# Attention block of a cross-attention and feed-forward layer: first loads laid out by partition, and the first queries taken tile by tile

## The chip, the cores and the metric

The kernel runs on one core of a Trainium2 chip. The metric is the device time of one execution in microseconds; before the change its median over three runs is 421.85 us (420.49 to 421.92).

## The reference

Eight sequences of 112 tokens (896 in all, width 512) attend to 375 context rows each, with 16 query heads on 4 key heads of width 32, a linear position bias per head and a key mask; then comes a feed-forward part with gated SiLU and ternary weights.

```python
x = x + _L0_xattn_ref(_layernorm(x), ctx_2048, ctx_2048, mask, Wq, Wk, Wv, Wo)
x = x + _L0_ffn_ref(_layernorm(x), w_gate_up, w_proj)
# attention: softmax(Q K^T / sqrt(32) + slope * (key - query), masked) V, then @ Wo
# ffn: silu(gate) * up -> rms_norm -> @ ternary(w_proj)^T; gate, up from ternary(w_gate_up)
```

## The kernel before, in words

It is written by hand for five engines, each with its own list of instructions; semaphores order them. TensorE (PE) takes the matrix products, ScalarE (ACT) copies out of PSUM and takes exponentials, VectorE (DVE) the layer norm, row maxima and weight quantisation, GpSimd (POOL) small powers and the feed-forward weights' loads, and SyncE (SP) the other loads.

The 896 tokens are seven tiles of 128 (`NT`); the queries are computed for a half of the batch (4 sequences, 448 columns) and one of four rows of heads at a time, so there are eight of them, `queries(0)` to `queries(7)`, the first four for the first half of the batch. A query needs the transposed, normalised tokens `xn_t`: tiles 0 to 3 cover the first half, 4 to 6 the rest of the second.

On PE the order is: three warm-up products (L815), `keys(0)` (L718), `values(0)` (L725), seven tiles turned (L826), `queries(0..3)` (L732), then the score rows of sequence 0 in four pieces (`row_products` L741 and `row_biases` L747, whose maxima DVE reads in L488) with `keys(1)`, `values(1)` and `queries(4..7)` between them, and the first piece of sequence 1. Then come the steps, one per sequence. `step(b)` holds the keys and values of sequence b+2, the scores of b (L756, L762), their exponentials (ACT L359), the maxima rows of b+1, the weighted values (L782) and sums (L790), and the means of the weights to quantise (L797). In step 0 there is no sequence before it, so the weighted values of `b - 1` are left out there.

The first score rows wait for `rows_in` (bias rows `k_rows` and `q_rows`, loaded by ACT, L322 and L324) and `bias_in` (the mask as four one-partition rows of 5.9 KB each, issued by SP, L229).

On SP the loads are issued in this order: `wk` (256 KB), `ctx(0)` (750 KB), four tiles of `x` (256 KB each), `wv` (256 KB), three tiles of `x`, `wq` (1024 KB), `ctx(1)`, the mask rows, `ctx(2)`. `wk`, `wv`, `wq`, `wo` and the contexts lie in memory row by row: a partition's data are four pieces of 512, 512, 2048, 2048 and 1500 bytes. ACT issues the identity (64 KB), the mask and `group_mean` (32 KB), then `k_rows` four times (64.5 KB each, on 11 partitions of one strip of 32) and `q_rows` twice (112 KB each). POOL waits for `wq` and `ctx(1)` before it loads feed-forward weights (L264).

Of the kernel before, what the change touches and what calls it, by code (L numbers as in the profile page):

```python
# [12 lines left out]
ALU = mybir.AluOpType  # L13
# [3 lines left out]
P = 128  # L17
# [61 lines left out]
def layer(nc, x, ctx_t, mask, wq, wk, wv, wo, w_gu, w_proj, k_rows, q_rows, ident, group_mean, out):  # L79
    with ExitStack() as stack:  # L80
# [124 lines left out]
        def _(sp):  # L205
            def load_ctx(b):
                sp.dma_start(ctx_sb[:, b % 2, :, :], ctx_t[b].rearrange("(c p) n -> p c n", p=P)).then_inc(ctx_in[b % 2], 16)

# [8 lines left out]

            sp.dma_start(wk_sb[:, :, :], wk.rearrange("(c p) n -> p c n", p=P)).then_inc(wk_in, 16)
# [19 lines left out]
            sp.wait_ge(q_done, 2 * R)  # L238
            sp.dma_start(wqo[:, :, :], wo.rearrange("(c p) n -> p c n", p=P)).then_inc(wo_in, 16)

# [14 lines left out]
        def _(pool):  # L255
# [10 lines left out]

            pool.wait_ge(wq_in, 16)
            pool.wait_ge(ctx_in[1], 16)
            load_weights(0)
# [47 lines left out]
        def _(act):  # L317
            act.dma_start(id_sb[:, :], ident).then_inc(id_in, 16)
            act.dma_start(mask_u8[:, :], mask).then_inc(mask_in, 16)
            act.dma_start(gm_sb[:, :], group_mean).then_inc(gm_in, 16)  # L320
            for g in range(G):
                act.dma_start(k_bias[DH * g + 1:DH * g + AROWS, :], k_rows).then_inc(rows_in, 16)  # L322
            for s in range(2):
                act.dma_start(q_bias[:, s, :], q_rows).then_inc(rows_in, 16)  # L324

# [15 lines left out]

            copy_keys(0, K_FIRST[0])
            copy_values(0, V_FIRST[0])
            for t in range(NT):
# [3 lines left out]
            for n in range(4):  # L348
                copy_queries(n)
            copy_keys(1, K_FIRST[1])  # L350
            copy_values(1, V_FIRST[1])
            for n in range(4, 2 * R):
                copy_queries(n)

# [28 lines left out]
            def step(b):  # L383
                if b + 2 < B:
                    copy_keys(b + 2)
                exp(b, 0, 0, B23)
                exp(b, 0, 1, B67)
                if b:
                    copy_sums(b - 1)
                if b % 2 == 0:  # L390
# [4 lines left out]
                exp(b, 1, 1, B01)  # L395
                if b + 2 < B:
                    copy_values(b + 2)
                copy_means(2 * b, B67)
                copy_means(2 * b + 1, B23)
                exp(b, 2, 0, B67)  # L400
                exp(b, 2, 1, B01)
# [63 lines left out]
        def _(dve):  # L465
            for t in range(NT + 2):
                if t < NT:
                    dve.wait_ge(x_in[t], 16)
                    dve.bn_stats(stats[:, t, :], x_sb[:, t, :]).then_inc(stats_done, 1)
                if 1 <= t <= NT:  # L470
                    dve.wait_ge(stats_done, t)
                    dve.bn_aggr(mv[:, t - 1, :], stats[:, t - 1, :]).then_inc(mv_done, 1)
                if t >= 2:
                    dve.wait_ge(rstd_done, t - 1)
                    dve.tensor_scalar(xn[:, t - 2, :], x_sb[:, t - 2, :], mv[:, t - 2, 0:1], rstd[:, t - 2:t - 1],
                                      ALU.subtract, ALU.mult).then_inc(xn_done, 1)
                if 1 <= t <= NT:
                    dve.wait_ge(mv_done, t)
                    dve.tensor_scalar(rstd[:, t - 1:t], mv[:, t - 1, 1:2], LN_EPS, None, ALU.add).then_inc(var_done, 1)
                if t == 3:  # L480
                    dve.wait_ge(mask_in, 16)
                    dve.tensor_scalar(mask_less[:, :], mask_u8[:, :], -1.0, None, ALU.add).then_inc(mask_ready, 1)
            dve.wait_ge(id_in, 16)
# [87 lines left out]

            maxima(0, 0, B67, B45)
            maxima(0, 1, B23, B67)
            maxima(0, 2, B45, B23)
            maxima(0, 3, B67, B45)
            split_max(0)
            copy_max(0, 2)
            maxima(1, 0, B23, B01)
# [135 lines left out]
        def _(pe):  # L714
# [57 lines left out]
            def weighted_values(b, c):  # L772
                pe.wait_ge(exp_done, score_pairs(b, c, 1))
                if c == 0:
                    pe.wait_ge(v_copied, b + 1)
                    if b:
                        pe.wait_ge(pv_copied, b)
                    else:
                        pe.wait_ge(mx_read, row_pairs(0, 3, 1))
# [40 lines left out]
            pe.wait_ge(id_in, 16)  # L820
            for t in range(NT):
# [7 lines left out]
            pe.wait_ge(xt_copied, NT)  # L829
            for n in range(4):  # L830
                queries(n)
# [4 lines left out]
            pe.wait_ge(q_copied, 1)  # L836
            row_products(0, 0, 0, B67)
            row_products(0, 0, 1, B45)
            row_biases(0, 0, B67, B45)
            keys(1, K_FIRST[1])  # L840
            pe.wait_ge(q_copied, 4)
            row_products(0, 1, 0, B23)
            pe.wait_ge(mx_read, row_pairs(0, 0, 0))
            row_products(0, 1, 1, B67)
            row_biases(0, 1, B23, B67)
            values(1, V_FIRST[1])
            pe.wait_ge(mx_read, row_pairs(0, 0, 1))
            row_products(0, 2, 0, B45)
            pe.wait_ge(mx_read, row_pairs(0, 1, 0))
            row_products(0, 2, 1, B23)  # L850
            row_biases(0, 2, B45, B23)
            pe.wait_ge(k_copied, 2)
            queries(4)
            pe.wait_ge(mx_read, row_pairs(0, 1, 1))
            row_products(0, 3, 0, B67)
            pe.wait_ge(mx_read, row_pairs(0, 2, 0))
            row_products(0, 3, 1, B45)
            row_biases(0, 3, B67, B45)
            pe.wait_ge(v_copied, 2)
            queries(5)  # L860
            pe.wait_ge(id16_ready, 1)
            pe.wait_ge(mx_read, row_pairs(0, 2, 1))
            turn_max(0, 2)
            pe.wait_ge(q_copied, 5)
            queries(6)
            pe.wait_ge(max_copied, 1)
            row_products(1, 0, 0, B23)
            pe.wait_ge(q_copied, 7)
            row_products(1, 0, 1, B01)
            row_biases(1, 0, B23, B01)  # L870
            pe.wait_ge(mx_read, row_pairs(0, 3, 0))
            queries(7)
            pe.wait_ge(gm_in, 16)

            def step(b):
# [6 lines left out]
                score_products(b, 0, 0, B23)  # L882
                if b == 0:
                    pe.wait_ge(q_copied, 2 * R)
                if more:
# [12 lines left out]
                if b:  # L898
                    weighted_values(b - 1, 2)
                    weight_sums(b - 1, 2)  # L900
                pe.wait_ge(mx_read, row_pairs(nxt, 1, 0))
                row_products(nxt, 2, 0, B01)
# [8 lines left out]
                score_biases(b, 1, B23, B01)  # L911
                pe.wait_ge(mx_read, row_pairs(nxt, 2, 1))
                if more:
                    values(b + 2)
# [5 lines left out]
                row_products(nxt, 3, 1, B23)  # L920
                row_biases(nxt, 3, B01, B23)

                if more:
# [202 lines left out]
```

## Time and profile before

| | |
|---|---|
| median of three runs | 421.85 us |
| the profiled execution's own time | 421.55 us |
| its span in the trace | 419.5 us |
| PE busy | 389.9 us (93%) |
| DVE, ACT, POOL busy | 275.4, 164.8, 50.4 us |
| mean granted clock of PE | 0.98 |

Busy time is that of an engine's instructions in the span of one profiled execution; the time of that execution is 2.05 us longer than its span.
### The profile page before, as it was taken

Reading aid. Unit: us, or ns where it says so; the run is one execution under the profiler, and the core shown is the slowest. Engines: PE = TensorE matmul, PEld = TensorE weight load, DVE = VectorE, ACT = ScalarE, POOL = GpSimd, SP = SyncE. Lnnn points to the kernel's source line nnn. Section 1 sums busy time; section 2 is a strip of 40 time slices with the busy share of each in tenths; the row PEclk is TensorE's granted clock in tenths of the full one; section 3 lists DMA queues with packets and bytes.
Section 4 is the critical chain, followed back from the end, with each engine's and each line's share of the span. In section 5 each row is a group of like instructions: output and inputs, shape, how many; then the busy total and the mean of one; then the engine's idle time right before and its main releaser. Section 6 shows DMA issues by size and latency. Waiting matters only on the chain.

```text
span 419.5 us, 5811 instructions
## 1 busy us (share of the span) xinstructions
PE 389.9 (93%) x2304; PEld 188.3 (45%) x2304; DVE 275.4 (66%) x466; ACT 164.8 (39%) x240; POOL 50.4 (12%) x47
## 2 busy tenths in 40 slices
PE   7689998999999998989899969999999999989796
PEld 2544543634454544343333335656544444444242
DVE  0801423387877777786988476678997788879701
ACT  1141113435453545364535343426745255524200
POOL 0320020004050504041411110000000000010000
PEclk9699999799999999999999989999999999999999
DMA  8975049930202020000000000000000000000101
GB/s 214 313 168 111 0 108 228 224 91 2 75 2 75 0 75 2 1 2 1 2 2 0 2 1 1 2 0 2 0 0 2 0 0 2 2 25 26 52 25 50
DMA packets 13190, 19.77 MB, mean 47 GB/s; under 512 B 1727, under 2 KB 9279, under 8 KB 13163
## 3 DMA queue, kind: packets, MB, share of 16 engines
q1 hardware_dynamic: 9212, 12.52, 9.6%
q0 software_dynamic: 3152, 6.29, 8.2%
q10 hardware_dynamic: 799, 0.60, 0.7%
q8 instruction: 18, 0.29, 0.3%
q14 instruction: 9, 0.07, 0.1%
HBM read 23.78 MB, written 1.84 MB: 61 GB/s over the span
## 4 chain that ended last, share of the span: by engine, by line
PE 69%; issue 13%; DVE 11%; DMA 3%; ACT 2%; SPq 1%; POOLq 0%; POOL 0%; DVEq 0%
PE pair L1001 14%; PE pair L725 7%; PE pair L741 6%; PE pair L732 6%; PE pair L756 6%; PE pair L803 6%; PE pair L1027 5%; PE pair L718 4%; PE pair L782 4%; PE pair L790 4%; DVE row_max L488 3%; DMA wv_sb<-wv 3%; PE pair L797 2%; DVE wqo L653 2%; PE pair L762 2%
## 5 line engine op out<-in xcount | busy, mean ns | idle before, releaser
L1001 PE MATMUL pair<-x2t,w_sb 128*128 128x384 f16 (+1 forms) x512 | 101.2, 356 | 3.3 <-DVE x2t L563 3.3
L488 DVE TENSOR_REDUCE row_max<-pair 112x2 f32<-112x750 f32 x64 | 57.1, 935 | 66.5 <-PE pair L747 66.5
L1001 PEld LDWEIGHTS pair<-x2t,w_sb 128*128 128x128 bf16 x512 | 50.4, 99 | 52.5 <-issue 4.1
L359 ACT ACTIVATE e_sb<-pair 125x896 f32<-125x896 f32 x48 | 41.4, 915 | 29.4 <-PE pair L762 29.4
L741 PE MATMUL pair<-k_sb,q_all 32*112 32x375 f32 x256 | 35.4, 514 | 7.0 <-ACT e_sb L359 5.4
L756 PE MATMUL pair<-q_all,k_sb 32*125 32x448 f32 x192 | 38.4, 588 | 2.8 <-DVE row_max L488 2.8
L430 ACT ACTIVATE ffn_f<-pair 128x384 f32<-128x384 f32 (+1 forms) x32 | 17.2, 538 | 44.5 <-PE pair L1001 44.4
L370 ACT ACTIVATE w_scale<-pair 128x1024 bf16<-128x1024 f32 x24 | 24.4, 1018 | 21.7 <-PE pair L797 21.7
L725 PE MATMUL pair<-wv_sb,ctx_sb 128*125 128x128 f32 x192 | 27.9, 312 | 3.7 <-DMA wv_sb<-wv 3.7
L725 PEld LDWEIGHTS pair<-wv_sb,ctx_sb 128*125 128x125 f32 x192 | 26.3, 222 | 8.3 <-DMA wv_sb<-wv 4.3
L732 PE MATMUL pair<-xo_t,wqo 128*128 128x448 f32 x64 | 25.4, 547 | 0.8 <-ACT xo_t L346 0.8
L803 PE MATMUL pair<-wqo,xo_t 128*128 128x512 f32 x56 | 25.5, 598 | 0.0
L286 POOL TENSOR_TENSOR w_hat<-w_hat,w_sb 128x1024 bf16<-128x1024 bf16 x6 | 12.7, 2122 | 104.8 <-DVE row_max L488 104.8
L364 ACT ACTIVATE w2abs<-w_sb 128x1024 bf16<-128x1024 bf16 x24 | 24.5, 1049 | 0.0
L718 PE MATMUL pair<-ctx_sb,wk_sb 128*128 128x375 f32 x64 | 22.2, 489 | 2.1 <-DMA ctx_sb<-ctx_t 2.1
L741 PEld LDWEIGHTS pair<-k_sb,q_all 32*112 32x112 f32 x256 | 12.2, 170 | 25.4 <-ACT e_sb L359 9.6
L510 DVE RECIPROCAL rec<-pair 128x448 f32<-128x448 f32 x8 | 23.6, 2948 | 0.0
L782 PE MATMUL pair<-e_sb,v_sb 125*32 125x448 f32 x192 | 23.0, 551 | 0.0
L790 PE MATMUL pair<-e_sb,ones 125*32 125x448 f32 x192 | 22.4, 539 | 0.0
L756 PEld LDWEIGHTS pair<-q_all,k_sb 32*125 32x125 f32 x192 | 13.5, 183 | 18.3 <-DVE row_max L488 9.0
L1027 PE MATMUL pair<-w_sb,e_sb 128*128 128x512 bf16 x84 | 18.8, 379 | 0.0
L630 DVE TENSOR_TENSOR ffn_f<-ffn_f 128x384 f32<-128x384 f32 (+1 forms) x30 | 18.5, 617 | 0.1
(96 smaller groups left out, 486.5 us busy)
## 6 DMA issues: line engine op xcount, KB each, us to landing
ctx_sb<-ctx_t SPq DMA_DIRECT2D x8, 750.0 KB, 5.1
w_sb<-w_gu POOLq DMA_DIRECT2D x4, 1024.0 KB, 11.2
w_sb<-w_proj POOLq DMA_DIRECT2D x1, 2048.0 KB, 26.2
x_sb<-x SPq DMA_DIRECT2D x7, 256.0 KB, 10.6
out<-wqo SPq DMA_DIRECT2D x7, 256.0 KB, 2.0
wqo<-wq SPq DMA_DIRECT2D x1, 1024.0 KB, 13.0
wqo<-wo SPq DMA_DIRECT2D x1, 1024.0 KB, 15.0
q_bias<-max_sb SPq DMA_DIRECT2D x32, 1.8 KB
```

Source lines behind the costliest of these rows:

```text
L359: act.activation(e_v[:, c, 2 * p:2 * p + 2, :], pair[at][0:KC, :, 0:RS], ACT.Exp).then_inc(exp_done, 1)
L488: dve.tensor_reduce(row_max[:, 2 * p:2 * p + 2, r], pair[at][0:S, :, 0:NKEY], AX_X, ALU.max) \
L718: last = pe.matmul(bank[at][:, 0:NKEY], wk_sb[:, c, :], ctx_sb[:, b % 2, c, :], start=(c == 0), stop=(c == KD - 1))
L725: last = pe.matmul(bank[at][0:KC, k * P:(k + 1) * P], ctx_sb[:, b % 2, c, k * KC:(k + 1) * KC], wv_sb[:, c, :], start=(c == 0), stop=(c == ...
L732: last = pe.matmul(bank[Q_BANK[n]][:, 0:HALF], wqo[:, c, r * P:(r + 1) * P], xn_t[:, c, half * HALF:(half + 1) * HALF], start=(c == 0), st ...
L741: pe.matmul(pair[at][0:S, k, 0:NKEY], q_all[strip, b, r * S:(r + 1) * S], k_sb[strip, b % 3, :], start=True, stop=False)
L756: pe.matmul(pair[at][0:KC, k, 0:RS], k_sb[strip, b % 3, c * KC:(c + 1) * KC], q_all[strip, b, :], start=True, stop=False)
L782: pe.matmul(bank[PV][to, 0:RS], v_sb[0:KC, b % 3, c, to], e_v[:, c, g, :], start=(c == 0), stop=(c == NC - 1))
L790: last = pe.matmul(bank[DEN][to, 0:RS], ones[0:KC, 0:DH], e_v[:, c, g, :], start=(c == 0), stop=(c == NC - 1))
L803: last = pe.matmul(bank[OUT_BANK[t]][:, :], o_t[:, r, t * P:(t + 1) * P], wqo[:, r, :], start=(r == 0), stop=(r == R - 1))
L1001: last = pe.matmul(bank[to][:, 0:cols], w_gu_v[:, j, c, col:col + P], x2t[:, part, c, at:at + cols], start=(c == 0 and part == 0), stop=(c ...
L1027: last = pe.matmul(bank[PROJ_BANK[t]][:, :], of(half, c)[:, i * P:(i + 1) * P], w_pr_v[:, c, :], start=(c == 0 and part == 0), stop=(c == ...
```

## The change

The host lays `wk`, `wv`, `wq`, `wo` and the contexts out by partition, so that a partition's data are one piece (2048 bytes for `wk` and `wv`, 8192 for `wq` and `wo`, 6000 for a context); the bytes are the same. SP issues `wv` before the tiles of `x` and `wq` before tiles 4 to 6. ACT issues `k_rows` and `q_rows` after its copy of `keys(0)`. DVE makes the mask rows first and normalises tiles 0 to 3, then 4 to 6. PE turns four tiles, takes two queries and begins with the score rows; tiles 4 to 6 and `queries(2)` to `queries(4)` come between the rows, and `queries(5)` to `queries(7)` within step 0. POOL waits for the last tile of `x` too before its first weight load.

```diff
-        Q_BANK = (0, 1, 2, 3, 0, 1, 0, 6)
+        Q_BANK = (0, 1, 0, 1, 4, 5, 4, 5)
...
-                sp.dma_start(ctx_sb[:, b % 2, :, :], ctx_t[b].rearrange("(c p) n -> p c n", p=P)).then_inc(ctx_in[b % 2], 16)
+                sp.dma_start(ctx_sb[:, b % 2, :, :], ctx_t[b].rearrange("p (c n) -> p c n", c=KD)).then_inc(ctx_in[b % 2], 16)
...
             load_ctx(0)
+            sp.dma_start(wv_sb[:, :, :], wv.rearrange("p (c n) -> p c n", c=KD)).then_inc(wv_in, 16)
             for t in range(4):
                 load_x(t)
-            sp.dma_start(wv_sb[:, :, :], wv.rearrange("(c p) n -> p c n", p=P)).then_inc(wv_in, 16)
+            sp.dma_start(wqo[:, :, :], wq.rearrange("p (c n) -> p c n", c=KD)).then_inc(wq_in, 16)
             for t in range(4, NT):
                 load_x(t)
-            sp.dma_start(wqo[:, :, :], wq.rearrange("(c p) n -> p c n", p=P)).then_inc(wq_in, 16)
             load_ctx(1)
...
             pool.wait_ge(wq_in, 16)
+            pool.wait_ge(x_in[NT - 1], 16)
             pool.wait_ge(ctx_in[1], 16)
...
+            copy_keys(0, K_FIRST[0])
+            for g in range(G):
+                act.dma_start(k_bias[DH * g + 1:DH * g + AROWS, :], k_rows).then_inc(rows_in, 16)
+            for s in range(2):
+                act.dma_start(q_bias[:, s, :], q_rows).then_inc(rows_in, 16)
+            copy_values(0, V_FIRST[0])
+            for t in range(4):
+                turned(t)
...
+            dve.wait_ge(mask_in, 16)
+            dve.tensor_scalar(mask_less[:, :], mask_u8[:, :], -1.0, None, ALU.add).then_inc(mask_ready, 1)
+            normalised(0, 3)
+            normalised(4, NT - 1)
...
+            def first_rows(r):
+                pe.wait_ge(q_copied, r + 1)
+                if r:
+                    pe.wait_ge(mx_read, row_pairs(0, r - 1, 0))
+                row_products(0, r, 0, B67)
+                if r:
+                    pe.wait_ge(mx_read, row_pairs(0, r - 1, 1))
+                row_products(0, r, 1, B23)
+                row_biases(0, r, B67, B23)
+            for t in range(4):
+                turn(t)
+            pe.wait_ge(wq_in, 16)
+            pe.wait_ge(xt_copied, 4)
+            queries(0)
+            queries(1)
+            pe.wait_ge(rows_in, 16 * (G + 2))
+            pe.wait_ge(bias_in, 16 * G)
+            pe.wait_ge(v_copied, 1)
+            first_rows(0)
...
+            turn_max(0, 5)
             pe.wait_ge(k_copied, 2)
+            pe.wait_ge(v_copied, 2)
             row_products(1, 0, 0, B23)
             row_products(1, 0, 1, B01)
             row_biases(1, 0, B23, B01)
+            queries(4)
```

PE from the turned tiles on, before (`xo_t` is `xn_t`, `e_sb` holds the normalised tokens, `pair` is PSUM):

```order
L826 MATMUL pair<-id_sb,e_sb 128x128 x28
L732 MATMUL pair<-xo_t,wqo 128x448 x16
L741 MATMUL pair<-k_sb,q_all 112x375 x4
L747 MATMUL pair<-k_bias,q_bias 112x375 x4
L718 MATMUL pair<-ctx_sb,wk_sb 128x375 x4
```

and now:

```order
L842 MATMUL pair<-id_sb,e_sb 128x128 x16
L747 MATMUL pair<-xo_t,wqo 128x448 x8
L756 MATMUL pair<-k_sb,q_all 112x375 x4
L762 MATMUL pair<-k_bias,q_bias 112x375 x4
L747 MATMUL pair<-xo_t,wqo 128x448 x4
L842 MATMUL pair<-id_sb,e_sb 128x128 x8
L756 MATMUL pair<-k_sb,q_all 112x375 x4
L762 MATMUL pair<-k_bias,q_bias 112x375 x4
L747 MATMUL pair<-xo_t,wqo 128x448 x4
L842 MATMUL pair<-id_sb,e_sb 128x128 x4
```

Twelve of the 28 transposes and all but two of the first queries now come behind the first score rows. PE in step 0, from the first score rows of sequence 1 to the values of sequence 2, before:

```order
L741 MATMUL pair<-k_sb,q_all 112x375 x4
L747 MATMUL pair<-k_bias,q_bias 112x375 x4
...
L756 MATMUL pair<-q_all,k_sb 125x448 x4
L762 MATMUL pair<-q_bias,k_bias 125x448 x4
L725 MATMUL pair<-wv_sb,ctx_sb 125x128 x12
```

and now, up to the last query (the two lines left out in each are rows like the first two):

```order
L762 MATMUL pair<-k_bias,q_bias 112x375 x4
L747 MATMUL pair<-xo_t,wqo 128x448 x4
...
L771 MATMUL pair<-q_all,k_sb 125x448 x4
L777 MATMUL pair<-q_bias,k_bias 125x448 x4
L747 MATMUL pair<-xo_t,wqo 128x448 x4
L740 MATMUL pair<-wv_sb,ctx_sb 125x128 x12
...
L747 MATMUL pair<-xo_t,wqo 128x448 x4
```

Three groups of four query products (`xo_t,wqo`) stand in the step: behind the first score rows, ahead of the values and behind the last score rows. ACT from its DMA issues on, before:

```order
L322 DMA k_bias<-k_rows 11x3000 x4
L324 DMA q_bias<-q_rows 128x448 x2
L328 ACT_TABLE_LOAD
L328 ACTIVATE k_sb<-pair 128x375
L332 ACTIVATE v_sb<-pair 125x384
L346 ACTIVATE xo_t<-pair 128x4x128 x7
L338 ACTIVATE q_all<-pair 128x4x112 x4
```

and now:

```order
L325 ACT_TABLE_LOAD
L325 ACTIVATE k_sb<-pair 128x375
L346 DMA k_bias<-k_rows 11x3000 x4
L348 DMA q_bias<-q_rows 128x448 x2
L329 ACTIVATE v_sb<-pair 125x384
L341 ACTIVATE xo_t<-pair 128x4x128 x4
L335 ACTIVATE q_all<-pair 128x4x112 x3
L341 ACTIVATE xo_t<-pair 128x4x128 x2
L335 ACTIVATE q_all<-pair 128x4x112
L341 ACTIVATE xo_t<-pair 128x4x128
```

The six issues of `k_bias` and `q_bias` rows stand between the copy of the keys and that of the values, and tiles and queries alternate.

## Rows read from the trace of the kernel before

**Rows 1.** Windows: stages; columns stretch, length, busy us by engine (x), PEclk, DMA share, GB/s.

```profile
0.00:25.80 25.80, 17.33 (x66) 10.56 (x67) 9.41 (x30) 6.08 (x10) 5.25 (x15) 0.87 0.85 245
25.80:62.10 36.30, 36.27 (x158) 18.57 (x159) 9.48 (x13) 4.78 (x9) 3.29 (x4) 1.00 0.41 85
62.10:86.80 24.70, 22.75 (x154) 11.92 (x152) 8.48 (x14) 10.63 (x13) 0.00 (x0) 0.86 1.05 207
86.80:108.90 22.10, 20.98 (x171) 9.95 (x169) 16.98 (x24) 10.63 (x13) 5.37 (x3) 1.00 0.11 36
```

**Rows 2.** Timeline of PE, 0 to 26 us; columns start, length, what, idle before and releaser.

```profile
1.03 5.33 PE L815 MATMUL pair<-ones 128*32 128x512 f32 x6 [1.03 <-POOL ones L257]
8.44 2.76 PE L718 MATMUL pair<-ctx_sb,wk_sb 128*128 128x375 f32 x8 [2.08 <-DMA ctx_sb<-ctx_t]
14.88 5.49 PE L725 MATMUL pair<-wv_sb,ctx_sb 128*125 128x128 f32 x24 [3.68 <-DMA wv_sb<-wv]
20.16 1.11 PE L826 MATMUL pair<-id_sb,e_sb 128*128 128x128 f32 x8
...
25.82 12.27 PE L732 MATMUL pair<-xo_t,wqo 128*128 128x448 f32 x32 [0.78 <-ACT xo_t L346]
```

**Rows 3.** DMA view: issues by tile, KB each, median us from issue to landing.

```profile
k_bias<-mask_less SPq DMA_DIRECT2D x4, 5.9 KB, 5.1
```

**Rows 4.** Windows: three stretches of the first loads.

```profile
3.00:6.50 3.50, 3.36 (x4) 0.35 (x2) 0.00 (x0) 0.89 (x1) 0.00 (x0) 1.00 1.06 351
6.50:11.50 5.00, 2.76 (x8) 1.44 (x8) 0.62 (x1) 0.65 (x2) 0.00 (x0) 1.00 1.07 211
11.50:19.50 8.00, 4.62 (x21) 4.62 (x22) 7.34 (x26) 0.22 (x1) 2.77 (x5) 0.62 1.06 366
```

**Rows 5.** Timeline of ACT, DMA issues and copies of tiles.

```profile
2.30 2.26 ACTq L322 DMA_DIRECT2D k_bias<-k_rows  x4
4.59 0.99 ACTq L324 DMA_DIRECT2D q_bias<-q_rows  x2
...
20.86 1.08 ACT L346 ACTIVATE xo_t<-pair 128x512 f32<-128x512 f32 x2
```

**Rows 6.** Timeline of DVE, first token tile.

```profile
10.88 0.69 DVE L469 BATCH_NORM_STATS2 stats<-x_sb 128x6 f32<-128x512 f32 x1 [10.88 <-DMA x_sb<-x]
...
13.86 0.55 DVE L475 TENSOR_SCALAR e_sb<-x_sb,mv,rstd 128x512 f32<-128x512 f32 x1
```

**Rows 7.** Timeline of POOL: first weight load.

```profile
24.86 1.64 POOL L264 DMA_DIRECT2D w_sb<-w_gu  x2 [3.40 <-DMA ctx_sb<-ctx_t]
```

**Rows 8.** Timeline of PE between first queries and step 0.

```profile
42.72 2.88 PE L725 MATMUL pair<-wv_sb,ctx_sb 128*125 128x128 f32 x24
45.54 0.90 PE L741 MATMUL pair<-k_sb,q_all 32*112 32x375 f32 x8
...
46.53 3.27 PE L732 MATMUL pair<-xo_t,wqo 128*128 128x448 f32 x8
49.73 0.90 PE L741 MATMUL pair<-k_sb,q_all 32*112 32x375 f32 x8
```

**Rows 9.** Timeline of PE in step 0 and step 1.

```profile
67.48 0.57 PE L741 MATMUL pair<-k_sb,q_all 32*112 32x375 f32 x2 [0.83 <-ACT e_sb L359]
...
73.67 5.14 PE L725 MATMUL pair<-wv_sb,ctx_sb 128*125 128x128 f32 x24
...
93.20 0.96 PE L782 MATMUL pair<-e_sb,v_sb 125*32 125x448 f32 x8
...
94.84 0.90 PE L741 MATMUL pair<-k_sb,q_all 32*112 32x375 f32 x8
```

**Rows 10.** Windows: TensorE clock around its two falls.

```profile
6.70:13.50 6.80, 2.76 (x8) 1.44 (x8) 1.96 (x5) 0.67 (x2) 0.24 (x1) 1.00 1.07 246
66.40:71.60 5.20, 3.25 (x34) 1.23 (x28) 2.88 (x4) 3.61 (x4) 0.00 (x0) 0.99 1.06 240
71.60:78.50 6.90, 6.90 (x31) 5.46 (x32) 0.70 (x1) 1.73 (x2) 0.00 (x0) 0.51 1.14 242
```

More of the change, by code:

```diff
@@ L320, in _ @@
             act.dma_start(gm_sb[:, :], group_mean).then_inc(gm_in, 16)
[L321 to L324, printed above, removed]
             def copy_keys(b, at=7):
@@ L340, in copy_queries, with turned @@
                     .then_inc(q_copied, 1)
-            copy_keys(0, K_FIRST[0])
-            copy_values(0, V_FIRST[0])
-            for t in range(NT):
+            def turned(t):
                 act.wait_ge(xt_done, t + 1)
@@ L347, in _ @@
                                ACT.Copy).then_inc(xt_copied, 1)
-            for n in range(4):
-                copy_queries(n)
+            copy_keys(0, K_FIRST[0])
[6 more added lines that the diff above has]
+                turned(t)
+            copy_queries(0)
+            copy_queries(1)
+            copy_queries(2)
+            turned(4)
+            turned(5)
+            copy_queries(3)
+            turned(6)
             copy_keys(1, K_FIRST[1])
             copy_values(1, V_FIRST[1])
-            for n in range(4, 2 * R):
-                copy_queries(n)
+            copy_queries(4)
             def exp(b, c, p, at):
@@ L389, in step @@
                     copy_sums(b - 1)
+                else:
+                    copy_queries(5)
                 if b % 2 == 0:
@@ L395, in step @@
                 exp(b, 1, 1, B01)
+                if b == 0:
+                    copy_queries(6)
                 if b + 2 < B:
                     copy_values(b + 2)
+                if b == 0:
+                    copy_queries(7)
                 copy_means(2 * b, B67)
@@ L465, in _, with normalised @@
         def _(dve):
[L466 to L482, printed above, removed]
+            def normalised(first, last):
+                for t in range(first, last + 3):
+                    if t <= last:
+                        dve.wait_ge(x_in[t], 16)
+                        dve.bn_stats(stats[:, t, :], x_sb[:, t, :]).then_inc(stats_done, 1)
+                    if first + 1 <= t <= last + 1:
+                        dve.wait_ge(stats_done, t)
+                        dve.bn_aggr(mv[:, t - 1, :], stats[:, t - 1, :]).then_inc(mv_done, 1)
+                    if t >= first + 2:
+                        dve.wait_ge(rstd_done, t - 1)
+                        dve.tensor_scalar(xn[:, t - 2, :], x_sb[:, t - 2, :], mv[:, t - 2, 0:1], rstd[:, t - 2:t - 1],
+                                          ALU.subtract, ALU.mult).then_inc(xn_done, 1)
+                    if first + 1 <= t <= last + 1:
+                        dve.wait_ge(mv_done, t)
+                        dve.tensor_scalar(rstd[:, t - 1:t], mv[:, t - 1, 1:2], LN_EPS, None, ALU.add).then_inc(var_done, 1)
+            dve.wait_ge(mask_in, 16)
+            dve.tensor_scalar(mask_less[:, :], mask_u8[:, :], -1.0, None, ALU.add).then_inc(mask_ready, 1)
+            normalised(0, 3)
+            normalised(4, NT - 1)
             dve.wait_ge(id_in, 16)
@@ L570, in maxima @@
                     read_max(b, r, p, at[p])
[L572 to L575, printed above, removed]
+            for r in range(R):
+                maxima(0, r, B67, B23)
             split_max(0)
-            copy_max(0, 2)
+            copy_max(0, 5)
             maxima(1, 0, B23, B01)
@@ L778, in weighted_values @@
                     else:
[L779 removed]
+                        pe.wait_ge(q_copied, 2 * R)
                 for g in range(G):
@@ L820, in _, with turn @@
             pe.wait_ge(id_in, 16)
-            for t in range(NT):
+            def turn(t):
                 pe.wait_ge(xn_done, t + 1)
@@ L900, in step @@
                     weight_sums(b - 1, 2)
+                else:
+                    pe.wait_ge(max_copied, 1)
+                    queries(5)
                 pe.wait_ge(mx_read, row_pairs(nxt, 1, 0))
@@ L912, in step @@
                 pe.wait_ge(mx_read, row_pairs(nxt, 2, 1))
+                if b == 0:
+                    pe.wait_ge(q_copied, 5)
+                    queries(6)
                 if more:
@@ L921, in step @@
                 row_biases(nxt, 3, B01, B23)
+                if b == 0:
+                    pe.wait_ge(q_copied, 6)
+                    queries(7)
                 if more:
```

62 lines of the change are left out of this document (20 added, 42 removed).

## The prediction

> **What bounds the kernel now.** I read the profile by stages first [rows 1]. PE is the bound: from its first query (25.8 us) to step 0 (62.1 us) it is busy 36.27 of 36.3 us at full clock. What can be won lies on both sides of that. Ahead of it PE is busy 17.33 of 25.8 us, with a mean clock of 0.87. Behind it, step 0 takes 24.7 us at a clock of 0.86 although it holds less than step 1, which takes 22.1 us at 1.00 and carries the weighted values of the sequence before.
>
> The timeline of PE says why the beginning is slow [rows 2]: keys wait for the context (8.44), values for `wv` (14.88, after 3.68 us of waiting), and because PE was busy only 2.76 of 6.8 us in that stretch, the clock then stands at half while the values run [rows 2, 10]: 5.49 us. Seven tiles are turned before the first query. In step 0 the clock falls again, after 5.2 us in which PE was busy 3.25 us with narrow products; for the next 6.9 us it is at 0.51 [rows 10], and the values cost 5.14 us [rows 9].
>
> The loads are the second thing to read [rows 4]: 351 GB/s until 6.5 us, 211 from 6.5 to 11.5, 366 from there. The slow stretch is the one in which the bias rows `k_rows` (11 partitions each), issued from 2.30 us [rows 5], come through the same engines.
>
> **The change part by part.** PE's products stay the same in number; I follow PE through the new order.
>
> 1. *To the first query.* `wk`, `ctx(0)`, identity and `group_mean` are 1102 KB. Counted from 3.0 us at 351 GB/s (343 KB per us) they are in at 6.2; `k_rows` is no longer among them. The warm-up ends at 6.36 [rows 2], so keys run 6.4 to 9.15 (2.76) instead of from 8.44. `wv` is next in the queue (0.75 us, so 6.95): values follow without a gap, until 12.0, if at full clock (2.88 us, as later [rows 8]). Bounded above by the 5.49 us at half clock; I take full clock, since PE is then busy nearly without a break from 1.0 us.
>  The four tiles of `x` (1024 KB, 3.0 us) are in from 7.7 to 9.95. In the trace the first normalised tile is ready 3.53 us after its statistics began, 0.57 us of it waiting for a tile that now is there [rows 6]; so 10.7, and one every 1.27 us: the fourth at 14.5.
>  ACT, though, is new on this path. Behind its copy of the keys (half a us, to 9.75) now stand six DMA issues, 2.26 + 0.99 us [rows 5], that lay in its idle time before. Their cover is gone: the copy of the values waits until 13.0, and the first tile's copy until 13.5. At 0.54 us a copy [rows 5] and 0.56 us a tile on PE [rows 2] (the third tile waits for the first copy) the fourth copy ends at 15.85. Normalising alone would give about the same. The first query starts at 15.95, if `wq` is there: behind `x` it needs 2.9 us, so 12.9, or 15 if all of it falls into a stretch at 211 GB/s. **25.8 becomes 15.95.**
>
> 2. *From there to step 0.* Five queries instead of eight: two at 3.07 (12.27 / 4) and three at 3.20 (start to start) [rows 2, 8], 15.7 us. Five groups of score rows at 0.99, 4.95; `keys(1)` 2.76 and `values(1)` 2.82; three tiles 1.65; and a new wait of 0.6 us for ACT's copy of `values(1)`, a copy and some hundredths, since the rows of sequence 1 now come right behind it (the small transpose lies beside it) [rows 2, 5, 8]. Sum 28.5 us, against 36.3. DVE's maxima (1.8 us for a group) lie beside the queries between the groups. Tiles 4 to 6 are needed from about 26 us; three tiles of `x` behind `wq` land by 18 at the latest of the rates, and 1.27 us each after that is covered.
>  The open price here is the **mask rows**. They are needed at 22.1, after two queries; before they were needed at 38. SP issues them behind `ctx(1)`, and the 5.9 KB took 5.1 us to land [rows 3]; `ctx(1)` itself was seen by POOL at 24.86 [rows 7]. Below: behind `x` come 1024 + 768 + 750 KB and 482 KB of bias rows; 5 us at 211 GB/s and the rest at 366 put the end at 20.5, no wait. Above: the same count for the kernel before gives 20.4 where the trace has 24.86, so 4.4 us of lag, and 2.8 us of wait. The bytes ahead are the same in both, so I take a value nearer the row: the mask at 24.1, **2.0 us of wait**. **36.3 becomes 30.5.**
>  The Trainium skill ("DMA: Bandwidth & Descriptors", section "Queues, rings and completion order") says that a DMA's increments land only after every earlier write of that engine, across its queues. [...]
>
> 3. *Step 0.* Step 1 without its weighted values (93.20 to 94.84, 1.64 us [rows 9]) is 22.1 - 1.6 = 20.5 us: that is step 0 at full clock. Three queries add 9.6, and 0.1 the wait for the last query's copy ahead of the first weighted values. **24.7 becomes 30.1**, for three queries moved in: without them it would be 20.5, so 4.2 us of the low clock and of waits go. The wait for the exponential (0.83 us) stays: it stands ahead of the first query [rows 9].
>
> Sum: 86.8 (25.8 + 36.3 + 24.7) becomes 15.95 + 30.5 + 30.1 = 76.55, a gain of 10.25 us. From step 1 on nothing is changed, but `wo` and the later contexts in larger pieces, which are loaded a step or more ahead; the feed-forward weights start a few us earlier. So the profiled execution's 421.55 us become **411.3 us**. Its time is 0.3 us under the median of the runs, which is less than they spread.
>
> **The rivals.**
>
> *No wait for the mask.* If the lag does not come back, since `k_rows` now hits the loads later and fewer pieces have to be issued, the mask is there at 22 and the time is 409.3. For it: the lower count above. Against it: 24.86.
>
> *The clock falls once more.* From 13.1 to 15.9 us PE waits for ACT for about 1.7 us, and at 22 for the mask. In the trace the clock fell after 2.76 of 6.8 us busy, and in step 0 after 3.25 of 5.2 [rows 10]. One such fall, 6.8 us at half clock, costs 3.4 us among queries: 414.7. Against it: the transposes and queries fill the array, as the products ahead of the fall in step 0 did not, and among the turned tiles PE waited too, 0.78 us ahead of the first query alone [rows 2], without a fall.
>  The Trainium skill ("TensorE: Matmul & The Clock Gate", Part 1) ties the low clock to an idle PE. By that rule short waits would not bring it and this rival falls away; the fall in step 0, with PE busy for 3.25 of 5.2 us, differs, and the measurement decides.
>
> *The layout brings nothing.* The context lands at 8.4 as now, because what set it was not the pieces or `k_rows`. Keys, values and tiles then come 2.0 us later, the first query at 18. Up to 2.0 us of that fall into the wait for the mask: 411.3 to 413.3, and 412.3 in the middle.
>
> *Slower: large pieces move at the rate of the slow stretch.* `k_rows` are pieces of 6000 bytes, and while they moved the rate was 211 GB/s [rows 4]. If it was their size and not the few partitions, contexts (6000) and `wq` (8192) move at 206 KB per us as well: all 5406 KB take 26.2 us, with 3.0 and the lag of 4.4 the mask is there at 33.6, and the first score rows wait 9.5 us more than forecast. The clock falls in that wait, 3.4 us: 424.2. It is slower than now as soon as the mask lands after about 31 us with a fall of the clock. Against it: `k_rows` writes 11 partitions at a time where the new pieces write all 128, and the tiles of `x`, pieces of 2048 bytes, ran at the low rate beside it and at 366 GB/s after it.
>
> **How the numbers follow.** Forecast 0.44, no wait 0.26, the clock 0.15, the layout 0.10, slower 0.04, something else 0.01. The range takes the first four with their bounds: below, no wait (409.3) less the spread of the runs (1.4), so 407.8; above, the clock (414.7) and 0.8 us if the mask takes its upper bound, so 415.5. Measurement tells changes over 0.5% (2.1 us) from none. Only the slow rival gives a time at or over 419.5; I put half of that and what is left beside it at no change: faster 0.94, same 0.03, slower 0.03.
>
> **What would show it.** Right: keys at 6.4, values directly behind at 2.9 us, the first query near 16, ACT's copy of the values late behind its issues; a wait on PE ahead of the first score rows, ended by the mask rows; clock 1.00 throughout step 0, and step 0 about 30 us. Wrong: keys still at 8.4; a clock of 0.5 between 13 and 30 us; the first query waiting for `wq`; a rate near 211 GB/s outside the few us of `k_rows`.

## The result, and the profile after

The changed kernel takes 410.83 us (median of four runs, 410.23 to 411.14) against 421.49 us (420.49 to 421.92) for the kernel before beside it: a ratio of 0.9749 [0.9726, 0.9771]. The profiled execution took 410.23 us with a span of 408.1 us and a mean clock of 0.996 (before 421.55, 419.5 and 0.98). By stages, with the marks of the prediction:

| | before | forecast | after |
|---|---|---|---|
| first query starts | 25.8 | 15.95 | 15.39 |
| from there to step 0 | 36.3 | 30.5 | 29.66 |
| step 0 | 24.7 | 30.1 | 30.07 |
| step 1 starts | 86.8 | 76.55 | 75.12 |

So 11.7 us are won when step 1 starts, and 11.4 of them reach the end of the span. The windows of the profile after, at these marks (columns as in [rows 1]):

```profile
0.00:15.40 15.40, 12.70 (x55) 6.81 (x55) 7.04 (x21) 4.43 (x7) 2.67 (x10) 1.00 0.90 311
15.40:45.05 29.65, 27.79 (x146) 15.35 (x146) 12.14 (x22) 4.62 (x9) 3.57 (x6) 1.00 0.66 128
45.05:75.12 30.07, 28.60 (x177) 13.98 (x177) 8.47 (x14) 12.16 (x16) 2.31 (x3) 1.00 0.96 199
75.12:97.26 22.14, 20.86 (x170) 9.95 (x170) 16.98 (x24) 10.63 (x13) 5.37 (x3) 1.00 0.11 37
```

The clock column is 1.00 in all four, where [rows 1] has 0.87 and 0.86 in the first and third. Step 1 is as long as before (22.14 against 22.10), so all that changed lies ahead of it. PE's timeline after, from the warm-up to step 0 (beside [rows 2, 8, 9]):

```profile
1.03 5.18 PE L830 MATMUL pair<-ones 128*32 128x512 f32 x6 [1.03 <-POOL ones L257]
6.15 2.79 PE L733 MATMUL pair<-ctx_sb,wk_sb 128*128 128x375 f32 x8
8.78 2.78 PE L740 MATMUL pair<-wv_sb,ctx_sb 128*125 128x128 f32 x24
11.40 1.04 PE L842 MATMUL pair<-id_sb,e_sb 128*128 128x128 f32 x8
12.95 0.63 PE L842 MATMUL pair<-id_sb,e_sb 128*128 128x128 f32 x4 [0.51 <-ACT xo_t L341]
13.96 0.66 PE L842 MATMUL pair<-id_sb,e_sb 128*128 128x128 f32 x4 [0.38 <-DVE e_sb L490]
15.39 6.25 PE L747 MATMUL pair<-xo_t,wqo 128*128 128x448 f32 x16 [0.78 <-ACT xo_t L341]
22.98 0.90 PE L756 MATMUL pair<-k_sb,q_all 32*112 32x375 f32 x8 [1.34 <-DMA q_bias<-q_rows]
...
50.36 0.57 PE L756 MATMUL pair<-k_sb,q_all 32*112 32x375 f32 x2 [0.84 <-ACT e_sb L367]
...
60.88 2.78 PE L740 MATMUL pair<-wv_sb,ctx_sb 128*125 128x128 f32 x24
```

Keys follow the warm-up, values follow the keys at half their former time (2.78 against 5.49 us), and the values of step 0 take 2.78 us where they took 5.14 [rows 9]. Two waits stand where there were none: 0.38 us for the fourth normalised tile, and 1.34 us ahead of the first score rows, which the trace puts down to `q_rows`. ACT's timeline after, beside [rows 5]:

```profile
8.98 0.48 ACT L325 ACTIVATE k_sb<-pair 128x375 f32<-128x375 f32 x1 [5.41 <-PE pair L733]
8.98 1.92 ACTq L346 DMA_DIRECT2D k_bias<-k_rows  x4
10.94 0.84 ACTq L348 DMA_DIRECT2D q_bias<-q_rows  x2
11.83 0.49 ACT L329 ACTIVATE v_sb<-pair 125x384 f32<-125x384 f32 x1 [2.36 <-PE pair L740]
12.21 1.08 ACT L341 ACTIVATE xo_t<-pair 128x512 f32<-128x512 f32 x2
```

The six issues begin with the copy of the keys, not behind it, and take 2.76 us: the copy of the values starts at 11.83, 0.27 us after PE ends them (8.78 + 2.78). The loads, as windows of three stretches (beside [rows 4]):

```profile
3.00:6.50 3.50, 3.50 (x5) 0.65 (x4) 0.18 (x1) 0.56 (x1) 0.00 (x0) 1.00 1.04 395
6.50:13.00 6.50, 5.99 (x41) 4.82 (x40) 4.88 (x15) 1.66 (x4) 1.91 (x4) 1.00 1.04 403
13.00:22.00 9.00, 7.48 (x24) 3.71 (x24) 4.63 (x14) 2.36 (x5) 3.61 (x6) 1.00 1.08 186
```

The slow stretch is still there and has moved behind the issues of `k_rows`. The mask rows lie in it, as the DMA view after says (median time from issue to landing at the end; 5.1 us in [rows 3]):

```profile
k_bias<-mask_less SPq DMA_DIRECT2D x4, 5.9 KB, 13.7
```

### The profile page after: what moved, and what is told of

The parts are those of the page before. It is cut to its first block, busy times and chain, and to the rows that moved or that the text cites. A ratio compares the mean times of both kernels' runs of the same rounds, so it can differ in the third digit from the quotient of the medians.

```text
span 408.1 us, 5797 instructions
## 1 busy us (share of the span) xinstructions
PE 381.3 (93%) x2286; PEld 183.5 (45%) x2304; DVE 275.7 (68%) x466; ACT 164.6 (40%) x240; POOL 50.5 (12%) x47
## 4 chain that ended last, share of the span: by engine, by line
PE 69%; issue 14%; DVE 11%; DMA 3%; ACT 2%; ACTq 0%; POOLq 0%; POOL 0%; DVEq 0%
PE pair L1021 14%; PE pair L756 6%; PE pair L818 6%; PE pair L771 6%; PE pair L733 5%; PE pair L1047 5%; PE pair L740 5%; PE pair L747 5%; PE pair L797 5%; PE pair L805 4%; DMA q_bias<-q_rows 3%; DVE row_max L505 3%; DVE wqo L668 2%; PE pair L812 2%; PE pair L777 2%
## 5 line engine op out<-in xcount | busy, mean ns | idle before, releaser
L771 PE MATMUL pair<-q_all,k_sb 32*125 32x448 f32 x192 | 37.4, 578 | 2.9 <-DVE row_max L505 2.9
L378 ACT ACTIVATE w_scale<-pair 128x1024 bf16<-128x1024 f32 x24 | 24.5, 1019 | 21.0 <-PE pair L812 21.0
L372 ACT ACTIVATE w2abs<-w_sb 128x1024 bf16<-128x1024 bf16 x24 | 24.5, 1049 | 0.0
L740 PEld LDWEIGHTS pair<-wv_sb,ctx_sb 128*125 128x125 f32 x192 | 21.7, 188 | 3.7 <-DVE row_max L505 2.6
L740 PE MATMUL pair<-wv_sb,ctx_sb 128*125 128x128 f32 x192 | 22.9, 276 | 0.0
```

What stands on the lines that cost most here:

```text
L740: last = pe.matmul(bank[at][0:KC, k * P:(k + 1) * P], ctx_sb[:, b % 2, c, k * KC:(k + 1) * KC], wv_sb[:, c, :], start=(c == 0), stop=(c == ...
L771: pe.matmul(pair[at][0:KC, k, 0:RS], k_sb[strip, b % 3, c * KC:(c + 1) * KC], q_all[strip, b, :], start=True, stop=False)
```

## The experiments

Three chips ran them, each with the kernel before beside them: a_old_layout, b_bias_early, c_queries_ahead and e_mask_first on one (before: 420.94 us), after_again, d_seven_tiles, g_split_rows and h_filled on another (420.39), the rest on a third (421.63). Times are compared within a chip and otherwise by their ratios to the kernel before. Executions of one kernel differ by whether the clock falls in them, so the mean clock over the executions is given where it matters.

### The old layout (a_old_layout)

```diff
-ctx_t[b].rearrange("p (c n) -> p c n", c=KD)
+ctx_t[b].rearrange("(c p) n -> p c n", p=P)
```

and likewise for `wk`, `wv`, `wq` and `wo`, with the host's arrays as they were; all orders are the change's.

> The change with the old layout of weights and contexts (pieces of 512, 1500 and 2048 bytes); orders as in the change. Theory (the bias rows ahead of the context, not the pieces, made the first loads late): keys start at 6.2 to 6.7 us, the first query at 15.4 to 16.1, the first score rows at 23 to 24; 0 to 1.0 us over the changed kernel (about 411 to 412). Rival (the layout carries the early start): keys at 8.4, first query near 17.6, 2 us or more over the changed kernel.

411.62 us (410.88 to 415.30), ratio 0.9789 [0.9755, 0.9822]. In its trace keys start at 6.62 us after 0.26 us of waiting for the context, the first query at 16.38, the first score rows at 23.98: 1.0 us behind the change from there on. The rate of the loads from 3.0 to 6.5 us is 349 GB/s where the change has 395, and from 6.5 to 13 us 381 against 403. The first query is 0.3 us later than the theory's range. In five traces of other runs that keep the change's layout and its start (after, after_again, c_queries_ahead, e_mask_first, g_split_rows) the first query starts between 15.39 and 15.95, and the loads run at 383 to 395 GB/s from 3.0 to 6.5 us. So the layout is worth 0.4 to 1.0 us; the ratios alone would not tell it.

### The bias rows at the start (b_bias_early)

```diff
+            for g in range(G):
+                act.dma_start(k_bias[DH * g + 1:DH * g + AROWS, :], k_rows).then_inc(rows_in, 16)
+            for s in range(2):
+                act.dma_start(q_bias[:, s, :], q_rows).then_inc(rows_in, 16)
...
             copy_keys(0, K_FIRST[0])
```

Here ACT issues them behind `group_mean`, as before the change.

> The change with ACT's issues of the bias rows back at the start. Theory (the bias rows slow what moves beside them): the rate falls to about 200 GB/s from 6 us on, the context lands at 7.5 to 8.3 instead of 5.7 and keys start there, the first query at 16.5 to 17.5; the mask rows land sooner, as no bias rows come late, so the first score rows start at 22.5 to 24; 0 to 1.5 us over the changed kernel. Rival (ACT's issue time behind the keys is the cost that counts): keys still at 6.2, the copy of the values right behind the values, first query before 15.4, up to 1 us under the changed kernel.

415.61 us (415.32 to 417.38), ratio 0.9879 [0.9852, 0.9907], some 4 to 5.5 us over the change by the ratios. The place was not the expected one: keys start at 5.92, after 0.28 us of waiting. The tiles of `x` are late instead. PE's timeline of this kernel:

```profile
13.98 0.63 PE L842 MATMUL pair<-id_sb,e_sb 128*128 128x128 f32 x4 [2.67 <-DVE e_sb L490]
...
19.62 9.05 PE L747 MATMUL pair<-xo_t,wqo 128*128 128x448 f32 x16 [0.78 <-ACT xo_t L345]
28.60 0.90 PE L756 MATMUL pair<-k_sb,q_all 32*112 32x375 f32 x8
```

and its windows from 6.5 us on:

```profile
6.50:10.50 4.00, 4.00 (x26) 3.11 (x26) 0.32 (x1) 0.48 (x1) 0.00 (x0) 1.00 1.02 178
10.50:15.00 4.50, 1.44 (x12) 1.03 (x10) 3.73 (x11) 0.85 (x2) 1.13 (x2) 1.00 1.04 390
15.00:25.20 10.20, 8.93 (x20) 4.89 (x21) 5.50 (x19) 2.03 (x4) 4.40 (x7) 0.50 0.89 226
```

The slow stretch is back at 6.5 us (178 GB/s). PE is busy 1.44 of 4.5 us behind it, and then the clock is at half for 10.2 us, under the two queries (9.05 us instead of 6.25). With a_old_layout this says that the context was late before through old pieces and early rows together: with either one gone, keys start by 6.6 us.

### The new loads under the old order of PE (f_loads_only)

```diff
             pe.wait_ge(wq_in, 16)
-            pe.wait_ge(xt_copied, 4)
-            queries(0)
-            queries(1)
+            pe.wait_ge(xt_copied, NT)
+            for n in range(4):
+                queries(n)
...
-            first_rows(0)
-            queries(2)
-            turn(4)
-            turn(5)
```

PE and what follows it (copies, maxima, banks) stand as before; layout, order of loads, bias rows, normalising and POOL's wait are the change's.

> The kernel before with the change's layout, order of loads, place of ACT's bias rows and order of normalising, but with PE's old order (seven tiles, then four queries, the last queries ahead of step 0). Theory (the earlier loads and PE's new order each carry about half): keys at 6.2 as in the change, but the first query at 20 to 21.5 and step 0 at 24 to 25 us with a fall of the clock; 415 to 418.5. Rivals: the loads carry nearly all (412 or less); PE's order carries all (420 or more).

421.48 us (419.59 to 423.66, twelve runs), ratio 1.0007 [0.9984, 1.0029]: nothing. Both its values and its first query are early, as its PE timeline shows:

```profile
8.73 2.78 PE L729 MATMUL pair<-wv_sb,ctx_sb 128*125 128x128 f32 x24
...
16.86 1.11 PE L830 MATMUL pair<-id_sb,e_sb 128*128 128x128 f32 x4 [2.02 <-DVE e_sb L477]
...
21.30 9.87 PE L736 MATMUL pair<-xo_t,wqo 128*128 128x448 f32 x19 [0.78 <-ACT xo_t L347]
...
72.49 5.32 PE L729 MATMUL pair<-wv_sb,ctx_sb 128*125 128x128 f32 x24
```

and its windows say where the 4.5 us (21.3 against 25.8) went:

```profile
16.20:26.40 10.20, 8.44 (x19) 4.67 (x20) 2.05 (x8) 1.79 (x3) 2.76 (x5) 0.50 1.08 204
26.40:60.00 33.60, 33.60 (x151) 17.12 (x150) 9.49 (x13) 4.78 (x9) 2.59 (x3) 1.00 0.32 72
60.00:67.40 7.40, 5.67 (x36) 2.67 (x34) 1.01 (x2) 3.96 (x6) 0.00 (x0) 0.99 1.03 262
67.40:77.70 10.30, 10.30 (x48) 7.18 (x48) 2.56 (x3) 2.41 (x3) 0.00 (x0) 0.51 1.14 215
```

Tiles 4 to 6 now come one by one behind DVE, PE waits, and the clock is at half for 10.2 us over the queries; in step 0 it is at half for 10.3 us, where before it was for 6.9 [rows 10]. Step 1 starts at 85.81, 1.0 us before the 86.8 of [rows 1]. "About half" for the early loads was wrong. The time is that of the second rival (420 or more); whether PE's order alone would bring the gain was not run.

### All seven tiles first (d_seven_tiles)

```diff
-            for t in range(4):
+            for t in range(NT):
                 turn(t)
             pe.wait_ge(wq_in, 16)
-            pe.wait_ge(xt_copied, 4)
+            pe.wait_ge(xt_copied, NT)
```

The rest of the change stays, the three queries within step 0 too.

> The change with all seven tiles turned ahead of the first query. Theory (the first query waits for the normalised tiles, which come one in 1.27 us): the first query starts at 20 to 20.5 instead of 15.4, the 1.34 us wait for the mask vanishes, the three tiles (1.65 us) no longer stand between the queries; 1.5 to 2.5 us over the changed kernel at the same clock. Rival (the order of the tiles hardly matters, since the mask bounds the first score rows): within 0.7 us of it.

417.74 us (415.21 to 418.51) against 411.74 for the change on the same chip: 6.0 us more, ratio 0.9923 [0.9893, 0.9952]. The first query starts at 21.55; the clock is at half from 16.7 us for 10.2 us, and the two queries take 8.90 us. I had priced the wait (1.5 to 2.5 us) and not the clock that falls in it.

### The change once more (after_again)

> The changed kernel itself once more, as the measure for the others of this chip. Theory (its short waits among the turned tiles and at the mask let the clock fall in some executions and not in others, by where the execution begins): times spread from 410.2 to about 414, the slower ones with a mean clock of 0.983 to 0.988. Rival (the changed kernel keeps its clock, and the spread of the experiments is their own): all within 410.2 to 411.3 at 0.992 or more.

411.74 us (409.65 to 413.11, six runs, clock 0.983 to 0.996), ratio 0.9784 [0.9749, 0.9819]. The profiled execution (412.39) shows a stretch at half clock that the first one did not have, in its windows:

```profile
187.00:189.00 2.00, 1.63 (x20) 0.60 (x16) 1.97 (x4) 0.99 (x2) 0.00 (x0) 0.96 0.00 0
189.00:191.00 2.00, 2.00 (x12) 0.83 (x16) 1.97 (x5) 0.73 (x1) 0.00 (x0) 0.50 0.00 0
```

In the first profile PE was busy 1.70 us in the same two microseconds ahead, and the clock stayed at 1.00. The stretch lasts 6.8 us (188.9 to 195.7, at 0.50). The profiles of c_queries_ahead, e_mask_first, g_split_rows, i_split_filled and j_ahead_filled have one of about that length near 190 us as well, the other profiles have none there.

### The mask rows first (e_mask_first)

```diff
-            load_ctx(1)
             for g in range(G):
                 sp.dma_start(k_bias[DH * g:DH * g + 1, :], mask_less[:, :]).then_inc(bias_in, 16)
+            load_ctx(1)
```

> The change with SP issuing the four mask rows ahead of the second context. Theory (PE's 1.34 us wait ahead of the first score rows is for the mask rows, which stand behind the second context): the wait shrinks to what the last q_rows leave, 0 to 0.8 us; 0.5 to 1.3 us under the changed kernel (about 409.7). Rival (it is for the q_rows, which the trace names): wait and time as in the changed kernel, within 0.3 us.

412.80 us (411.02 to 415.55), ratio 0.9805 [0.9771, 0.9839]: no gain. The profiled execution had a fall of the clock ahead of the place in question, so its wait is no clean measure. PE's timeline:

```profile
15.73 7.95 PE L747 MATMUL pair<-xo_t,wqo 128*128 128x448 f32 x16 [0.78 <-ACT xo_t L341]
23.92 0.90 PE L756 MATMUL pair<-k_sb,q_all 32*112 32x375 f32 x8 [0.25 <-DMA q_bias<-q_rows]
```

The queries end some 2 us later than in the change, and still PE waits 0.25 us, for `q_rows`. The mask rows landed 10.7 us after their issue (median of four), the last of them, issued at 9.0 us, 11.1 us after it: at 20.1 us, 3.8 us ahead of the score rows. In the change the last mask row is in at 22.9 (issued at 9.4, 13.5 us to land) and the score rows start at 22.98, so there the mask and the rows that ACT loads came in together. Moving the mask ahead of `ctx(1)` alone does not bring the start forward.

### The first two sequences' rows ahead (g_split_rows)

```diff
-act.dma_start(k_bias[DH * g + 1:DH * g + AROWS, :], k_rows).then_inc(rows_in, 16)
+act.dma_start(k_bias[DH * g + 1:DH * g + AROWS, 0:2 * NKEY], k_rows[:, 0:2 * NKEY]).then_inc(rows_in, 16)
...
+act.dma_start(k_bias[DH * g + 1:DH * g + AROWS, 2 * NKEY:], k_rows[:, 2 * NKEY:]).then_inc(rest_in, 16)
```

The mask rows are split in the same way, their first part ahead of `ctx(1)`; PE waits for the rest at the start of step 0.

> The change with the bias and mask rows loaded in two parts: what sequences 0 and 1 need first, the rest behind. Theory (PE waits 1.34 us for rows that are slow to move and mostly not needed yet): the wait goes, the first score rows start at 21.6 to 21.9; 1.0 to 1.4 us under the changed kernel at the same clock. Rival (the wait is for the number of DMAs on the queue, not for their bytes): first score rows at 22.5 or later; within 0.4 us of it or above.

411.92 us (409.73 to 413.27), ratio 0.9783 [0.9745, 0.9821], no different from after_again. The clock fell in the profiled execution too, at 16 us (queries 7.86 us), and no wait is left at the score rows (23.53). Inconclusive until the clock was held, below.

### Useless products in PE's waits (h_filled, i_split_filled)

```diff
+                if t:
+                    pe.matmul(bank[0][0:DH, 0:FILL[t]], ones[:, 0:DH], ones[:, 0:1].to_broadcast([P, FILL[t]]), start=True, stop=True)
```

`FILL` is (0, 256, 192, 384) columns, behind the turned tiles 1 to 3. i_split_filled has g_split_rows' edit besides. Both only add products that nothing reads.

> The change with three extra products of no use (0.2 to 0.6 us) in PE's waits among the turned tiles. Theory (those waits let the clock fall in some executions): no execution has 0.5 between 13 and 22 us; the spread of the times narrows and the median comes 0.3 to 1.5 us under that of the changed kernel run beside it. Rival (the falls come from elsewhere): same spread and same median, within 0.3 us, or above by the extra products' length (up to 0.9 us).

> The split rows and the filled waits together. Theory (the wait for the rows is real at full clock, and only hidden where the clock falls among the queries): the first score rows start right behind the second query, at about 22.2; every execution at a mean clock of 0.992 or more; 409.0 to 410.0, 0.6 to 1.4 us under the filled kernel (410.58). Rival (the wait moves elsewhere): within 0.4 us of the filled kernel.

h_filled: 410.58 us (410.10 to 411.48, clock 0.992 to 0.996 in all five runs), ratio 0.9767 [0.9735, 0.9798], 1.2 us under after_again on the same chip; the intervals overlap, and the profile of after_again has no fall at 16 us to save, only the one at 189. What speaks for the cause are the clocks' ranges and a count: of the six profiles that turn four tiles first, with ACT's rows late and no filling (after, after_again, a_old_layout, c_queries_ahead, e_mask_first, g_split_rows), three fall at 16 us; of the four filled ones none does. The fall near 190 us stands in two of the filled ones, so filling at the start has no hold on it. From 13 to 22 us PE is busy 8.75 of 9.0 us and the clock is 1.00. The wait for the rows remains, 1.13 us, with the first rows at 23.38.

i_split_filled: 409.73 us (409.26 to 410.65), ratio 0.9733 [0.9707, 0.9759]. The first query starts at 15.45 and the score rows at 21.63, without a wait. So the wait was real, and fewer bytes ahead of the first rows end it. The edit also has the first part of the mask ahead of `ctx(1)`, which alone did not do it (e_mask_first). The times of h_filled and i_split_filled are not told apart by their ratios; the starts of the score rows are (23.38 and 21.63).

### Queries 5 to 7 ahead of step 0 (c_queries_ahead, j_ahead_filled)

```diff
             queries(4)
+            pe.wait_ge(max_copied, 1)
+            queries(5)
+            pe.wait_ge(q_copied, 5)
+            queries(6)
+            pe.wait_ge(q_copied, 6)
+            queries(7)
```

They are taken out of step 0; j_ahead_filled has h_filled's products too.

> The change with queries 5 to 7 ahead of step 0 instead of within it. Theory (without wide products step 0 loses the clock and its waits stay open): the clock falls in step 0 to 0.5 for some 3 to 7 us, step 0 and the three queries together take 34 instead of 30.1 us; 3 to 4.5 us over the changed kernel (about 414.5). Rival (the place of the queries does not matter, the clock held for another reason): clock 1.00 in step 0, at most 1 us over the changed kernel.

> The filled kernel with queries 5 to 7 ahead of step 0. Theory (without the queries step 0 loses the clock in most executions): 2.5 to 4.5 us over the filled kernel's 410.58, with a mean clock of 0.983 or less, and a fall in step 0 in the profiled execution. Rival (queries in step 0 only fill its waits, the clock holds without them): 0.2 to 0.8 us over it, mean clock 0.992 or more.

c_queries_ahead: 414.37 us (413.67 to 416.58), ratio 0.9853 [0.9823, 0.9883]. The time is the expected one, but the expected fall is not in its profiled execution: the clock fell at 16 us and stayed at 1.00 in step 0, which took 21.4 us. j_ahead_filled: 414.90 us (414.37 to 415.67), ratio 0.9857 [0.9831, 0.9883] where h_filled has 0.9767, so some 3.8 us more; its windows in step 0:

```profile
54.23:63.40 9.17, 7.39 (x49) 3.36 (x47) 2.60 (x3) 4.64 (x6) 0.00 (x0) 1.00 1.08 262
63.40:70.20 6.80, 6.62 (x29) 5.18 (x30) 0.97 (x2) 1.73 (x2) 0.00 (x0) 0.50 1.24 208
```

After 7.39 busy us of 9.17 with no query among them, the clock is at half for 6.8 us, and step 0 takes 24.5 us where 20.5 was forecast for it at full clock. Of the 4.2 us that the prediction gave to the moved queries 4.0 are there in this execution: 3.1 of them the clock (24.5 against 21.4), 0.9 waits. In c_queries_ahead's only the 0.9 are. All ten profiles with the queries within step 0 have the clock at 1.00 there; of the four without them (the kernel before, f_loads_only and these two) three fall. So without the queries the fall is frequent, and not certain.

### The best version (k_split_filled_q4)

```diff
             turn_max(0, 5)
+            queries(4)
             pe.wait_ge(k_copied, 2)
             pe.wait_ge(v_copied, 2)
```

This is i_split_filled with `queries(4)` in the place where PE waits for the copy of `values(1)`.

> The split rows, the filled waits and query 4 moved ahead of the first score rows of sequence 1. Theory (the 0.6 us wait for ACT's copy of the second values, counted in the prediction, is on the path): it goes, 0.4 to 0.7 us under the split and filled kernel run beside it; about 408.9. Rival (another wait opens behind it, for the maxima ahead of the first scores of step 0): within 0.2 us of it.

409.31 us (408.26 to 410.83), ratio 0.9736 [0.9706, 0.9766]. By the ratio it is not told apart from i_split_filled. In its profiled execution, with a span of 406.5 us, step 0 starts at 43.38 (43.69 there, 45.05 in the change), 0.3 us earlier where 0.4 to 0.7 were expected; from the first query on PE no longer waits:

```profile
0.00:15.40 15.40, 13.41 (x60) 7.09 (x60) 6.87 (x20) 4.34 (x7) 2.66 (x10) 1.00 0.90 322
15.40:43.38 27.98, 27.97 (x147) 15.09 (x146) 10.52 (x22) 5.24 (x11) 3.29 (x5) 1.00 0.62 126
```

It is the lowest median of all runs, 12.3 us under the kernel before on its chip; the change stands 10.7 and 8.7 us under it on its two.

## Why the prediction was right, and where its steps were off

The forecast was 411.3 us and the median is 410.83. Each of its three terms was in place, and the runs say how far they stand on their own. Part of the closeness is luck: the forecast was for the profiled execution, which took 410.23 us, and its first two terms were too long by 0.56 and 0.84 us; the other three executions had a lower mean clock (0.992 against 0.996), which brings the median nearer.

1. **To the first query** (forecast 15.95, measured 15.39). Keys and values came as told. The step on ACT was mis-sized: I put its six issues behind the copy of the keys and had the copy of the values at 13.0; they run beside that copy, and it is at 11.83. Their delay was put at 1.0 us behind the values (12.0) and is 0.27 at most. What then sets the start is not ACT's copies but the fourth normalised tile, at 13.9 (I had 14.5); PE waits 0.38 us for it.
2. **To step 0.** Without its wait the stage is 29.66 - 1.34 = 28.3 us, forecast 28.5. The wait for the mask rows was put at 2.0 us and is 1.34. I named the mask alone, and that is half of the cause: in e_mask_first the mask is in by 20.1 us and PE still waits for `q_rows` until 23.92, and in i_split_filled, with a quarter of `k_rows` ahead, the wait is gone. The lag I read from `ctx(1)` (24.86), as if the mask rows landed with it. They do not. The Trainium skill ("DMA: Bandwidth & Descriptors", section "Queues, rings and completion order") has a DMA's increment follow the earlier writes of the same DMA engine, across queues, and says that completion is not first in, first out per issuing engine. The kernel before agrees, in its view of `k_bias`:

```profile
L229 SPq DMA_DIRECT2D k_bias<-mask_less x4: 813/824/1027, 15.9 to 18.7; - x4
...
DMA to landing us min/median/max: 4.8/5.1/6.3
```

The first of these mask rows lands at 20.7 us and the last at 25.0, three of the four ahead of `ctx(1)`, which was issued on the same queue at 8.84, 7 us before the first of them, and took 15.4 us, until 24.2. So the size of the wait came near, with its cause half named.

3. **Step 0** (forecast 30.1, measured 30.07; the terms as written add up to 30.2). The clock stays at 1.00, as in all ten profiles with the queries in the step. That it would have fallen without them is shown by j_ahead_filled for its execution, and not by c_queries_ahead's, where step 0 kept its clock.

What I did not say, and f_loads_only shows, is that the terms cannot be had singly. The early loads are worth nothing under the old order of PE: the first query is 4.5 us earlier, and the clock gives nearly all of it back, first over the queries and again in step 0. d_seven_tiles says the same from the other side: with tiles 4 to 6 ahead again, more than half of the gain is gone. The order of PE under the old loads, bias rows early and old pieces together, was not tried, nor were the order of SP's loads, DVE's order and POOL's wait each by itself.

Of the **rivals**, "no wait for the mask" fell (PE waits 1.34, 0.94 and 1.13 us there in three traces, for `q_rows` by their rows). "The layout brings nothing" fell by its sign (keys start at 6.15 and not at 8.4), though 1.0 us is the most that the layout brings. The one on the other side, large pieces at the rate of the slow stretch, fell: 403 GB/s with them, and 186 or 178 some 4 us after the issues of `k_rows` and `q_rows` begin, at 13 us or at 6.5. "The clock falls once more" was no rival but something that happens in some executions and not in others: e_mask_first, g_split_rows and c_queries_ahead, which turn the same four tiles ahead of the same two queries as the change, each lost 1.6 to 1.7 us in those queries (I had 3.4) and had the fall near 190 us besides, and after_again had that one alone. The Trainium skill ("TensorE: Matmul & The Clock Gate", Part 1), which ties the low clock to an idle PE, agrees with the first profile, where short waits brought no fall, and not with those three. The measurement decides. How busy PE was just before does not tell them apart: of the 3.2 us ahead of 16.2 it was busy 1.56, 1.78 and 1.79 in the three that fell, and 2.04 in the first profile, 1.80 in after_again and 1.40 in a_old_layout, which did not. The same part says of a kernel's start that the number of slow products varies from run to run, and these falls, though later, vary from execution to execution as well.

## What to carry to other kernels

In this kernel an earlier start of the bound engine was worth only what it could then do without waiting: order the work so that dense products stand where the next data are awaited, and price each wait with the stretch at low clock that may follow it. Where one group of loads slows all others, put it behind what is needed first, and send ahead only the part that the first products read. Before crediting a gain to a part of a change, run that part alone, since here one half alone gave nothing.

## What was not expected of the hardware

- The clock's first fall lasted 10.2 us in b_bias_early, d_seven_tiles and f_loads_only, against 6.8 us (13.1 to 19.9, at 0.53) in the kernel before and 3.4 us in c_queries_ahead (16.1 to 19.5, at 0.50) and e_mask_first (the same, at 0.51). In the first three PE took tiles singly, with waits between them, during the fall.
- The same program had the fall at 189 us in one execution and not in another, with PE busy 1.63 and 1.70 of 2.0 us ahead of the place. One more fall, later, is in every profile of this document, the first of the change too (234.6 to 238.0, at 0.51).
- With `k_rows` and `q_rows` under way all loads together run at 178 or 186 GB/s, against 390 and 403 without them, and the DMA engines are as busy (a share of 1.02 to 1.08) in both. Whether it is the 11 partitions of `k_rows` or something else in these rows, no run tells.
- ACT's DMA issues start together with the activation ahead of them (both at 8.98 us) and hold back the one behind a little: it starts 0.27 us after PE's values end, and 0.03 in the kernel before (20.40 against 14.88 + 5.49), where the issues lay elsewhere.
